# A graph layer with routed experts on one core: the gate computed from rows before their second normalisation, with other step numbers for the groups

## The chip, the core and the metric

The kernel runs on one core of a Trainium2 chip. A core has five engines that run side by side and meet at semaphores: TensorE (matmul and transpose, PE), VectorE (DVE), ScalarE (ACT), GpSimd (POOL) and SyncE (SP), which issues transfers. ACT, SP and POOL each have a queue of DMA transfers of their own. The metric is the device time of one execution in microseconds.

## The reference

6250 nodes with 256 features, 100000 edges sorted by destination, 8 experts of which each node uses 2:

```python
x = x + gnn(layernorm(x), ...)
x = x + ffn(layernorm(x))

# gnn: attention over the edges of each node, 4 heads of 64
e = leaky_relu(a_src[src] + a_dst[dst]); p = exp(e - m[dst])
out = segment_sum(p / denom[dst] * h_src[src]) + bias
out = layernorm(out) * ln_gamma + ln_beta
out = where(out > 0, out, prelu_w * out)

# ffn
gate_logits = x_flat @ Wg + bg + bias
topk_vals, topk_idx = top_k(gate_logits, 2); topk_w = softmax(topk_vals)
h = relu(x @ W1[e] + b1[e]); y = h @ W2[e] + b2[e]
out = sum of the two y, weighted with topk_w
```

All is in f32; where matmuls run in reduced parts, each operand is split into a high and a low part and three products are added.

## The kernel before

**Stages.** The rows are 49 tiles of 128 nodes. Stage 1 normalises x and writes a table of h_src. The edge stage gathers messages for 98 supersteps of 1024 edges and adds them up per node in `acc`. Each stage is a block of five engine programs and ends when all five are through. The last stage makes x1 from the sums, routes it, runs the experts and merges.

**Groups, chunks and blocks.** In the last stage the tiles form 7 groups of 7 tiles (TG = 7). Groups 0 and 1 (DIRECT = 2) are read from `acc` in SBUF, the others from sums_dram, to which SP stores them at the end of the edge stage. Four chunks hold 1, 2, 3 and 1 groups. When the rows of a chunk have been routed they lie in x_sorted, sorted by expert, and are worked off in blocks of 128 rows with one expert each: 21, 35, 49 and 21 blocks, 126 in all (chunk borders at block 21, 56 and 105). y_sorted takes the results; per tile, two gathers and a merge bring them back.

**What sets the order.** Every engine runs one hand-written loop `for n in range(STEPS)`. Group g does the piece of work with offset k at step n = START[g] + k (`stage_group(n, k)`); block b has step BLK0 + b. Engines work strictly in their own program order and wait at semaphores. Offsets before the change: 0 scale_sums, 1 add_bias, 2 to 4 statistics and roots of the first norm, 5 and 6 first_norm (ScalarE), 7 and 8 affine, 9 and 10 negative and positive part, 12 add_x, 14 to 16 statistics and roots of the second norm, 14 store_x1 (SP), 17 and 18 second_norm (ScalarE), 18 to 21 columns and gate (TensorE transposes a normalised tile, ScalarE copies it, TensorE multiplies with wg), 19 load_sums of group g + 3 (SP), 22 and 23 choose_first and choose_second, 24 shares and ranks, 25 places and, for the last group of a chunk, block_table (VectorE), 25 to 28 scatter (GpSimd, two indirect transfers per tile). rows_in_order(g) stands at ORDER_STEP[g], the merges at MERGE_STEP.

**In a block's step** b, TensorE runs first_layer(b+2), x_columns(b+3), hidden_columns(b+1), second_layer(b); ScalarE x_high(b+3), hidden_high(b+1), hidden(b+2), y_out_of_bank(b); VectorE x_low(b+3) and hidden_low(b+1), then the groups' work. x comes through two buffers (XB = 2). SP stores y(b), which needs the copy y_out_of_bank(b), then loads block b+5. fill_pads writes eight pads of 128 rows; it stands inside load_block of a chunk's first block and waits for table_ready.

**The gate.** wg has its row 0 subtracted and the biases in its first row, and the normalised tile has 1.0 in its first column, so that one product gives the logits. The bias parts (b2 in three bf16 pieces) are made at step 1 of the last stage and go through DRAM to bias_rows; ScalarE waits for their landing.

## Time and profile before

| what | us |
|---|---|
| median of 3 runs | 1960.81 |
| lowest and highest | 1958.96, 1960.92 |
| the profiled execution | 1957.28 |
| its span, first to last instruction | 1955.3 |
| TensorE busy | 1371.1 (70%) |
| VectorE busy | 1133.5 (58%) |
| GpSimd busy | 979.3 (50%) |
| ScalarE busy | 396.4 (20%) |
| granted TensorE clock, share of full speed | 0.844 |

Busy shares are averages over stages with different limits. A timeline row gives start, duration, engine (with q: its sequencer), line, operation, tiles written and read, count, and in brackets the idle time before with what ended it. "issue" is time in which the engine waited for nothing that the profile shows.

### The profile page before, as it was taken

Reading aid. Unit: us, or ns where it says so; the run is one execution under the profiler, and the core shown is the slowest. Engines: PE = TensorE matmul, PEld = TensorE weight load, DVE = VectorE, ACT = ScalarE, POOL = GpSimd, SP = SyncE. Lnnn points to the kernel's source line nnn. Section 1 sums busy time; section 2 is a strip of 40 time slices with the busy share of each in tenths; the row PEclk is TensorE's granted clock in tenths of the full one; section 3 lists DMA queues with packets and bytes.
Section 4 is the critical chain, followed back from the end, with each engine's and each line's share of the span. In section 5 each row is a group of like instructions: output and inputs, shape, how many; then the busy total and the mean of one; then the engine's idle time right before and its main releaser. Section 6 shows DMA issues by size and latency. Waiting matters only on the chain. (4 is left out here: it accounts for less than half of the span.)

```text
span 1955.3 us, 31611 instructions
## 1 busy us (share of the span) xinstructions
PE 1371.1 (70%) x7624; PEld 1096.2 (56%) x7625; DVE 1133.5 (58%) x2517; ACT 396.4 (20%) x1118; POOL 979.3 (50%) x1007
## 2 busy tenths in 40 slices
PE   0936656767668777787887830288587888999893
PEld 0724445555546556666666730167475676788783
DVE  6665555566566666676677745667575543333253
ACT  0810000000000000000000001144253443444341
POOL 0037777777777777777777700204324222410163
PEclk9966777887888888888899975589798899999897
DMA  5256555555555555555555554344345343432375
GB/s 170 91 190 169 153 140 150 161 158 152 142 152 161 160 150 150 145 159 158 148 138 156 148 161 178 119 101 120 112 125 148 106 125 103 141 107 89 102 223 151
DMA packets 182605, 279.17 MB, mean 143 GB/s; under 512 B 40852, under 2 KB 129173, under 8 KB 181676
## 3 DMA queue, kind: packets, MB, share of 16 engines
q0 software_dynamic: 51600, 134.71, 26.0%
q1 hardware_dynamic: 119202, 120.44, 19.4%
q10 hardware_dynamic: 11642, 22.37, 3.6%
q14 instruction: 120, 0.98, 0.2%
q8 instruction: 41, 0.67, 0.1%
HBM read 211.22 MB, written 70.48 MB: 144 GB/s over the span
## 5 line engine op out<-in xcount | busy, mean ns | idle before, releaser
L629 POOL DMA_INDIRECT msg<-h_src_table,idx x784 | 761.5, 971 | 247.6 <-issue 247.6
L849 PE MATMUL ps_agg<-msg,sel_e 128*128 128x260 f32 x2336 | 647.7, 443 | 74.4 <-DVE sel_e L747 74.4
L849 PEld LDWEIGHTS ps_agg<-msg,sel_e 128*128 128x128 f32 x2336 | 512.5, 223 | 188.7 <-DVE sel_e L747 93.0
L1103 POOL DMA_INDIRECT x_sorted<-xn,slot_i x98 | 109.4, 1116 | 319.7 <-DVE slot_i L1376 292.0
L723 DVE TENSOR_TENSOR msg<-msg,ps_w 128x2048 f32<-128x2048 f32 x98 | 223.3, 2278 | 0.3 <-ACT ps_w L639 0.3
L747 DVE SCALAR_TENSOR_TENSOR sel_e<-ps_col,block_base,dst_f 128x1024 f32<-128x1024 f32 x146 | 187.1, 1281 | 41.9 <-issue 41.9
L639 ACT ACTIVATE ps_w<-score 128x32 f32<-128x32 f32 x98 | 19.7, 201 | 901.4 <-DVE score L717 901.4
L826 PE MATMUL ps_tab<-node_parts,sel_n 128*128 x1168 | 51.8, 177 | 191.7 <-DVE sel_n L690 184.6
L1445 DVE TENSOR_TENSOR xTl<-ps_x,xTh 128x256 fp32r<-128x256 f32 x126 | 53.3, 423 | 225.5 <-ACT xTh L1198 225.4
L1121 POOL DMA_INDIRECT S<-y_sorted,slot_i x84 | 80.2, 955 | 205.2 <-DMA y_sorted<-yb 139.0
L690 DVE TENSOR_SCALAR sel_n<-row_b,node_id 128x1024 bf16<-128x1024 int16 x146 | 71.5, 512 | 171.7 <-issue 166.7
L1637 PE MATMUL ps_y<-w2h,hh 128*128 x504 | 158.6, 315 | 0.0
L826 PEld LDWEIGHTS ps_tab<-node_parts,sel_n 128*128 128x128 bf16 x1168 | 39.0, 98 | 209.1 <-issue 206.2
L1638 PE MATMUL ps_y<-w2l,hh 128*128 x504 | 145.4, 288 | 0.0
L1639 PE MATMUL ps_y<-w2h,hl 128*128 x504 | 144.7, 287 | 0.0
L1613 PE MATMUL ps_h<-w1h,xTh 128*128 x252 | 109.9, 436 | 41.3 <-DVE xTl L1445 20.8
L1637 PEld LDWEIGHTS ps_y<-w2h,hh 128*128 128x128 f32 x504 | 97.5, 193 | 15.7 <-issue 1.3
L1453 DVE TENSOR_TENSOR hl<-ps_t,hh 128x256 fp32r<-128x256 f32 x252 | 95.0, 418 | 16.9 <-ACT hh L1211 16.5
L1615 PE MATMUL ps_h<-w1h,xTl 128*128 x252 | 104.2, 413 | 0.0
L1614 PE MATMUL ps_h<-w1l,xTh 128*128 x252 | 104.0, 413 | 0.0
L1639 PEld LDWEIGHTS ps_y<-w2h,hl 128*128 128x128 f32 x504 | 98.5, 196 | 0.0
L1638 PEld LDWEIGHTS ps_y<-w2l,hh 128*128 128x128 f32 x504 | 98.2, 195 | 0.0
(197 smaller groups left out, 1788.3 us busy)
## 6 DMA issues: line engine op xcount, KB each, us to landing
row_b<-dst SPq DMA_DIRECT2D x98, 256.0 KB, 3.9
xb<-x_sorted SPq DMA_DIRECT2D x126, 128.0 KB
y_sorted<-yb SPq DMA_DIRECT2D x126, 128.0 KB
msg<-h_src_table,idx POOLq DMA_INDIRECT x784
h<-in_W ACTq DMA_DIRECT2D x32, 256.0 KB
w_dram<-w2s SPq DMA_DIRECT2D x32, 256.0 KB
h_src_table<-hs SPq DMA_DIRECT2D x7, 910.0 KB, 4.3
xs<-in_x SPq DMA_DIRECT2D x7, 896.0 KB, 5.9
```

The source lines that it names most:

```text
L629: nc.gpsimd.indirect_dma_start(out=msg[:, u, r, :], out_offset=None, in_=table, in_offset=bass.IndirectOffsetOnAxis(ap=idx[:, u, r:r + 1], ...
L723: nc.vector.tensor_tensor(h4, h4, ps_w[:, u % 2, 0:ET * HEADS].rearrange("p (r h) -> p r h", h=HEADS).unsqueeze(3) .to_broadcast([P, ET, H ...
L747: nc.vector.scalar_tensor_tensor(out=sel_e[:, slot, :, :], in0=ps_col[:, 0:P].unsqueeze(1).to_broadcast([P, ET, P]), scalar=block_base[:, ...
L849: m = nc.tensor.matmul(ps_agg[:, slot, 0:ROW], sel_e[:, slot, r, :], msg[:, u, r, :], start=r == 0, stop=r == ET - 1)
L1103: nc.gpsimd.indirect_dma_start(out=x_sorted[cc], out_offset=bass.IndirectOffsetOnAxis(ap=slot_i[:, q, t:t + 1], axis=0), in_=xn2[:, g % 2, ...
L1453: nc.vector.tensor_tensor(hl[:, b % 2, part], ps_t[:, v, 0:D], hh[:, b % 2, part].bitcast(F32), ALU.subtract).then_inc(hl_ready, 1)
L1613: nc.tensor.matmul(ps_h[:], high, w1h[:, e, k, :], start=k == 0, stop=False)
L1614: nc.tensor.matmul(ps_h[:], high, w1l[:, e, k, :], start=False, stop=False)
L1615: i = nc.tensor.matmul(ps_h[:], low, w1h[:, e, k, :], start=False, stop=k == KD - 1)
L1637: nc.tensor.matmul(ps_y[:, 0:D], high, w2h[:, e, m, :], start=False, stop=False)
L1638: nc.tensor.matmul(ps_y[:, 0:D], high, w2l[:, e, m, :], start=False, stop=False)
L1639: i = nc.tensor.matmul(ps_y[:, 0:D], low, w2h[:, e, m, :], start=False, stop=m == KH - 1)
```

## The change

The gate takes the logits from x1 itself: TensorE transposes S, the rows before their second normalisation, wg has its mean over the 256 rows subtracted, and VectorE multiplies the product with the row's 1/std and adds the biases. The columns of the mean-free wg make the mean of the row drop out. columns and gate move from offsets 18 to 21 to 15 to 18, second_norm to 18 and 19, choose_first to 20, choose_second and exponential to 21, shares and ranks to 23, places, table and scatter to 24. The mean of wg and the bias parts are made in stage 1. START and BLK0 are new: group 1 starts at 18 instead of 11, the first block's step is 34 instead of 28, so in steps of blocks groups 2 to 6 start at -7, 2, 11, 20, 29 (before -9, 0, 8, 17, 32). The sums leave on ScalarE's queue in the last stage. In a step, TensorE's gate and ranks stand behind second_layer, ScalarE's work for groups between the block's work and y_out_of_bank, and SP loads block b+4 before it stores y(b). fill_pads stands at offset 24 of a chunk's last group.

```diff
-START = [0, 11, 19, 28, 36, 45, 60]
-BLK0 = START[0] + 28
+START = [0, 18, 27, 36, 45, 54, 63]
+BLK0 = START[0] + 34
-ORDER_STEP = [37, 47, 49, 74, 75, 76, 90]
+ORDER_STEP = [36, 60, 62, 88, 89, 90, 95]
...
@@ stage 1, ScalarE @@
+                    act.dma_start(b2s[:], b2.rearrange("e (q c) -> (e q) c", c=16)).then_inc(b2_in, 16)
                     act.dma_start(rows[:], dst_row).then_inc(rows_in, 16)
...
+                    act.dma_start(wg_all[:], Wg.partition_broadcast(P)).then_inc(wg_in, 16)
+                    act.wait_ge(b2_ready, 1)
+                    for part in range(3):
+                        act.dma_start(b2_dram[part].rearrange("(p c) -> p c", c=16), bpart[:, part, :]).then_inc(b2_out, 16)
...
@@ stage 1, VectorE; the bias parts stand at its head @@
                     chunk_pairs(dve, statistics)
-                    dve.drain()
+                    dve.wait_ge(wg_in, 16)
+                    nc.vector.tensor_reduce(wg_mean[:], wg_all[:].rearrange("p d e -> p e d"), AX.X, ALU.add)
+                    dve.drain()
+                    nc.vector.tensor_scalar(wg_mean[:], wg_mean[:], 1.0 / D, None, ALU.mult)
                     inverse_root(nc, meanvar[:, :, 1], roots, root_i, rstd[:])
...
@@ edge stage, SP @@
-                    for g in range(DIRECT, GRP):
-                        sp.dma_start(sums_tiles[:, g * TG:(g + 1) * TG, :], acc[:, g * TG:(g + 1) * TG, :]).then_inc(sums_out[g], 16)
...
@@ last stage, SP @@
                 def load_sums(g):
                     if g >= 3:
                         sp.wait_ge(xn2_ready, TG * (g - 2))
+                        sp.wait_ge(xq_done, TG * (g - 2))
...
                     if k == 0:
-                        fill_pads(cc)
+                        sp.wait_ge(pads_out, 16 * NX * (cc + 1))
...
+                    g = stage_group(n, 24)
+                    if g in LAST_GROUP:
+                        fill_pads(CHUNK_OF_GROUP[g])
                     if n == BLK0 - 1:
-                        for b in range(XB + 3):
+                        for b in range(XB + 2):
                             load_block(b)
                     b = block_of(n)
                     if b is not None:
+                        if b + 2 + XB < NBLK:
+                            load_block(b + 2 + XB)
                         store_block(b)
-                        if b + 3 + XB < NBLK:
-                            load_block(b + 3 + XB)
...
@@ last stage, ScalarE @@
+                for g in range(DIRECT, GRP):
+                    act.dma_start(sums_tiles[:, g * TG:(g + 1) * TG, :], acc[:, g * TG:(g + 1) * TG, :]).then_inc(sums_out, 16)
...
                 def load_w2():
-                    for g in range(DIRECT, GRP):
-                        act.wait_ge(sums_out[g], 16)
+                    act.wait_ge(sums_out, 16 * (GRP - DIRECT))
                     act.wait_ge(scaled, DIRECT)
...
-                def load_biases():
-                    act.wait_ge(bpart_ready, 1)
...
-                    act.wait_ge(bpart_out, 48)
...
@@ last stage, VectorE @@
                     dve.wait_ge(logit_done, TG * (g + 1))
-                    nc.vector.tensor_copy(logit[:], ps_g[:, 0:TG * NX].rearrange("p (t e) -> p t e", e=NX))
+                    nc.vector.tensor_tensor(logit[:], ps_g[:, 0:TG * NX].rearrange("p (t e) -> p t e", e=NX), wide(rstd[:, 1, :]), ALU.mult)
+                    dve.drain()
+                    nc.vector.tensor_tensor(logit[:], logit[:], gate_b[:, 0, :].unsqueeze(1).to_broadcast([P, TG, NX]), ALU.add)
...
-                    if n == 1:
-                        prepare_weights()
+                    if n == 6:
+                        prepare_gate()
...
@@ last stage, TensorE, columns @@
-                        pe.wait_ge(xn2_ready, t + 1)
+                        if j == 0:
+                            x1_complete(pe, g)
...
-                            i = nc.tensor.transpose(ps_q[:, t % 2, k * P:(k + 1) * P], xn2[:, g % 2, j, k * P:(k + 1) * P], ident[:])
+                            i = nc.tensor.transpose(ps_q[:, t % 2, k * P:(k + 1) * P], S[:, g % 3, j, k * P:(k + 1) * P], ident[:])
```

Three places of the new order, as the instructions stand in a row on one engine.

ScalarE from the start of the last stage to the first block's x, before. L1139 to L1143 load small tensors, L1157 stores the bias parts, L1165 is first_norm, L1174 second_norm, L1182 columns, L1186 exponential:

```order
L1139 DMA hpre<-in_b 128x16
...
L1152 DMA w2h<-w_dram 128x4096 x2
L1152 DMA w2l<-w_dram 128x4096 x2
L1157 DMA b_dram<-bpart 128x16 x3
L1159 DMA bias_rows<-b_dram 3x2048
L1165 ACTIVATE S<-S,nmr,rstd 128x256 x14
L1174 ACTIVATE xn<-S,nmr,rstd 128x255 x7
L1182 COPY xTg<-ps_q 128x256 x7
L1186 ACTIVATE share<-gap 128x7
L1165 ACTIVATE S<-S,nmr,rstd 128x256 x7
L1198 CAST xTh<-ps_x 128x256
```

The same place in the changed kernel (L1160 stores the sums, L1178 is first_norm, L1195 columns, L1187 second_norm, L1211 x_high):

```order
L1160 DMA sums_dram<-acc 128x7x260 x5
L1161 DMA wg<-in_Wg 128x2x8
...
L1164 DMA bias_rows<-b_dram 3x2048
L1172 DMA w2h<-w_dram 128x4096 x2
L1172 DMA w2l<-w_dram 128x4096 x2
L1178 ACTIVATE S<-S,nmr,rstd 128x256 x7
L1195 COPY xTg<-ps_q 128x256 x7
L1187 ACTIVATE xn<-S,nmr,rstd 128x255 x7
L1199 ACTIVATE share<-gap 128x7
L1178 ACTIVATE S<-S,nmr,rstd 128x256 x11
L1211 CAST xTh<-ps_x 128x256
```

The stores of the bias parts are gone from in front of first_norm and the stores of the sums are new; the copies for the gate stand ahead of second_norm; and group 1's seven activations, which stood between group 0's first and second, stand behind group 0's exponential, with four of group 2.

VectorE between group 0's second roots (nmr) and its choice, before:

```order
L1306 SCALAR_TENSOR_TENSOR nmr<-meanvar,rstd 128x7
L1313 TENSOR_TENSOR S<-S,vec 128x7x256 x2
L1269 TENSOR_SCALAR rden<-S 128x28
L1271 RECIPROCAL rden<-rden 128x28
L1274 TENSOR_TENSOR S<-S,rden 128x7x256
L1317 SCALAR_TENSOR_TENSOR X<-S,vec 128x1792
L1285 TENSOR_TENSOR S<-S,vec 128x7x256
L1322 SCALAR_TENSOR_TENSOR S<-S,X 128x7x256
L1292 BN_STATS stats<-S 128x6 x4
L1344 COPY logit<-ps_g 128x56
```

And in the changed kernel:

```order
L1319 SCALAR_TENSOR_TENSOR nmr<-meanvar,rstd 128x7
L1298 TENSOR_TENSOR S<-S,vec 128x7x256
L1357 TENSOR_TENSOR logit<-ps_g,rstd 128x56
L1359 TENSOR_TENSOR logit<-logit,gate_b 128x56
L1344 TENSOR_REDUCE top<-logit 128x7
```

Six wide operations of groups 1 and 2 stood there; one, group 1's bias, is left, and the others stand behind group 0's block table.

SP in the steps of blocks 1 and 2 before, where load_sums(4) (L1005) falls; L1032 loads a block's x, after a register load, and L1037 stores y:

```order
L1037 DMA y_sorted<-yb 128x256
L991 TENSOR_LOAD btab
L992 ISA
L1032 DMA xb<-x_sorted 128x256
L1005 DMA S<-sums_dram 128x7x260
L1037 DMA y_sorted<-yb 128x256
L991 TENSOR_LOAD btab
L992 ISA
L1032 DMA xb<-x_sorted 128x256
```

In the changed kernel load_sums(4) (L1023) falls in the step of block 3:

```order
L1054 DMA y_sorted<-yb 128x256
L1023 DMA S<-sums_dram 128x7x260
L1008 TENSOR_LOAD btab
L1009 ISA
L1049 DMA xb<-x_sorted 128x256
L1054 DMA y_sorted<-yb 128x256
```

The load of a block's x now follows the load of sums directly, with the y store behind it. The eight pads stand at the same place of the steps of blocks 17, 44 and 53, and ahead of the first blocks for chunk 0.

## Rows read from the trace of the kernel before

**Rows 1.** The page, part 1: busy time, share of the span, instructions.

```profile
PE 1371.1 (70%) x7624; PEld 1096.2 (56%) x7625; DVE 1133.5 (58%) x2517; ACT 396.4 (20%) x1118; POOL 979.3 (50%) x1007
```

**Rows 2.** Busy by stretch, L1632 alone: PE (count), PEld (count), PEclk, DMA share, GB/s.

```profile
1283.00:1380.50 97.50, 4.83 (x17) 1.55 (x17) 0.95 0.45 121
1380.50:1408.50 28.00, 0.28 (x1) 0.09 (x1) 0.61 0.35 118
1408.50:1528.50 120.00, 5.39 (x19) 1.73 (x19) 0.91 0.47 134
1528.50:1673.00 144.50, 7.56 (x26) 2.38 (x26) 0.90 0.36 109
1673.00:1821.00 148.00, 10.56 (x38) 3.46 (x38) 1.00 0.36 108
1821.00:1838.00 17.00, 0.67 (x2) 0.19 (x2) 0.70 0.32 106
```

**Rows 3.** Timeline, 1144 to 1205, up to group 0's x1.

```profile
1144.12 7.23 SPq L621 DMA_DIRECT2D sums_dram<-acc  x5
...
1165.22 0.18 DVE L1269 TENSOR_SCALAR rden<-acc 128x28 f32<-128x28 f32 x1 [10.73 <-DMA vec<-in_prelu_w]
...
1171.10 2.56 DVE L1292 BATCH_NORM_STATS2 stats<-S 128x6 f32<-128x256 f32 x7
...
1174.38 0.17 DVE L78 TENSOR_SCALAR roots<-meanvar 128x7 f32<-128x7 f32 x1
...
1177.38 0.17 DVE L1306 SCALAR_TENSOR_TENSOR nmr<-meanvar,rstd 128x7 f32<-128x7 f32 x1
...
1190.85 3.55 ACT L1165 ACTIVATE S<-S,nmr,rstd 128x256 f32<-128x256 f32 x7 [60.48 <-DMA b_dram<-bpart]
...
1202.91 2.02 DVE L1328 TENSOR_TENSOR S<-S 128x1792 f32<-128x1792 f32 x1
```

**Rows 4.** The chain that ended last, single pieces: start, duration, what.

```profile
1171.90 18.61 DMA b_dram<-bpart
...
1300.85 6.15 DMA xb<-x_sorted
...
1829.60 2.10 DMA xb<-x_sorted
...
1889.98 4.02 DMA xb<-x_sorted
```

**Rows 5.** Timeline, 1224 to 1273: group 0's gate, choice, scatter, first block.

```profile
1224.55 1.88 PE L1577 MATMUL ps_g<-wg,xTg 128*128 128x8 f32 x8 [2.02 <-ACT xTg L1182]
...
1233.13 1.02 PE L1577 MATMUL ps_g<-wg,xTg 128*128 128x8 f32 x4 [0.46 <-ACT xTg L1182]
...
1235.34 0.20 DVE L1344 COPY logit<-ps_g 128x56 f32<-128x56 f32 x1
...
1248.53 1.02 POOL L1103 DMA_INDIRECT x_sorted<-xn,slot_i  x1 [96.63 <-DVE slot_i L1376]
...
1272.46 0.42 DVE L1445 TENSOR_TENSOR xTl<-ps_x,xTh 128x256 fp32r<-128x256 f32 x1 [15.11 <-ACT xTh L1198]
```

**Rows 6.** Timeline of VectorE in stage 1.

```profile
6.50 1.21 DVE L350 TENSOR_REDUCE lohi<-rows 98x1 f32<-98x1024 int32 x1
```

**Rows 7.** Tile X, 1232 to 1245: group 1's x, last line.

```profile
DMA to landing us min/median/max: 6.1/6.1/6.1
```

**Rows 8.** Timeline of SP's issues: sums; eight pads.

```profile
1295.66 0.66 SPq L1005 DMA_DIRECT2D S<-sums_dram  x1
...
1609.06 6.06 SPq L1020 DMA_DIRECT2D x_sorted<-vec  x8
```

**Rows 9.** Timeline of VectorE, 1640 to 1665: step 57 and the first merge of chunk 1.

```profile
1640.99 0.42 DVE L1445 TENSOR_TENSOR xTl<-ps_x,xTh 128x256 fp32r<-128x256 f32 x1 [2.19 <-ACT xTh L1198]
...
1647.13 0.16 DVE L1420 SCALAR_TENSOR_TENSOR btab<-col 128x1 int32<-128x1 f32 x1
...
1663.46 0.48 DVE L1460 SCALAR_TENSOR_TENSOR S<-S,wts 128x256 f32<-128x256 f32 x1 [8.27 <-DMA S<-y_sorted,slot_i]
```

More of the change, by code:

```diff
@@ L54 @@
 XB = 2
[L55 to L56 removed]
+START = [0, 18, 27, 36, 45, 54, 63]
+BLK0 = START[0] + 34
 MERGE_STEP = ([BLK0 + KBLK[0] + 3 + 3 * k for k in range(TG)] + [BLK0 + BASE[2] + 3 + 3 * k for k in range(2 * TG)]
               + [BLK0 + BASE[3] + 2 + 6 * k // 7 for k in range(3 * TG)] + [BLK0 + NBLK + 4 + k for k in range(TG)])
[L59 removed]
+ORDER_STEP = [36, 60, 62, 88, 89, 90, 95]
 STEPS = BLK0 + NBLK + TG + 8
[L61 to L62 removed]
+assert not any(START[g] + 19 < n < START[g] + 24 for n in ORDER_STEP for g in range(GRP))
+assert all(ORDER_STEP[g] > START[g] + 27 and ORDER_STEP[g] > START[LAST_GROUP[CHUNK_OF_GROUP[g]]] + 24 for g in range(GRP))
 assert TILES % CH == 0 and NSUP % SLOTS == 2 and GRP * TG == TILES == TG * sum(CHUNK_GROUPS)
@@ L1129, in _ @@
                     for part in range(4):
-                        g = stage_group(n, 25 + part)
+                        g = stage_group(n, 24 + part)
                         if g is not None:
@@ L1215, in _ @@
                         load_w2()
-                        load_biases()
-                    g = stage_group(n, 5)
-                    if g is not None:
-                        first_norm(g, 0, 4)
-                    g = stage_group(n, 6)
-                    if g is not None:
-                        first_norm(g, 4, TG)
-                    g = stage_group(n, 17)
-                    if g is not None:
-                        second_norm(g, 0, 4)
-                    g = stage_group(n, 18)
-                    if g is not None:
-                        second_norm(g, 4, TG)
-                    for part in range(4):
-                        g = stage_group(n, 18 + part)
-                        if g is not None:
-                            for j in range(2 * part, min(2 * part + 2, TG)):
-                                columns(g, j)
                     if n == BLK0 - 1:
@@ L1244, in _ @@
                             x_high(b + 3)
+                        if b + 2 < NBLK:
+                            hidden(b + 2)
                         if b + 1 < NBLK:
                             hidden_high(b + 1)
-                        if b + 2 < NBLK:
-                            hidden(b + 2)
-                        y_out_of_bank(b)
-                    g = stage_group(n, 23)
+                    g = stage_group(n, 5)
+                    if g is not None:
+                        first_norm(g, 0, 4)
+                    g = stage_group(n, 6)
+                    if g is not None:
+                        first_norm(g, 4, TG)
+                    for part in range(4):
+                        g = stage_group(n, 15 + part)
+                        if g is not None:
+                            for j in range(2 * part, min(2 * part + 2, TG)):
+                                columns(g, j)
+                    g = stage_group(n, 18)
+                    if g is not None:
+                        second_norm(g, 0, 4)
+                    g = stage_group(n, 19)
+                    if g is not None:
+                        second_norm(g, 4, TG)
+                    g = stage_group(n, 21)
                     if g is not None:
                         exponential(g)
+                    if b is not None:
+                        y_out_of_bank(b)
             @block.vector
@@ L1658, in _ @@
                             x_columns(b + 3)
-                    for part in range(4):
-                        g = stage_group(n, 18 + part)
-                        if g is not None:
-                            gate(g, 2 * part, min(2 * part + 2, TG))
                     if n == BLK0 - 1:
@@ L1675, in _ @@
                         second_layer(b)
+                    for part in range(4):
+                        g = stage_group(n, 15 + part)
+                        if g is not None:
+                            gate(g, 2 * part, min(2 * part + 2, TG))
+                    g = stage_group(n, 23)
+                    if g is not None:
+                        ranks(g)
 def kernel(**inputs):
```

70 lines of the change are left out of this document (32 added, 38 removed).

## The prediction

> **What bounds the kernel now.** I read the page's first part, then busy time by stretch with the counts of second-layer starts (L1632, one per block), the timeline of the gap before the first block, and single waits in the blocks. No engine is full over the span [rows 1]. The last stage starts at 1151.75 us and needs 131 us before the first second-layer matmul at 1283.1. The first normalisation of group 0 has its factors at 1177.55, but ScalarE starts it at 1190.85: it stands behind the bias parts, whose last store takes 18.61 to land [rows 3, 4]. Then VectorE handles groups 1 and 2 between the steps of group 0's gate, and its slots reach GpSimd only at 1248.53 [rows 5].
>
> In the blocks, 38 of them take 148.0 us with TensorE always busy: 3.9 us each is the floor. The first 17 take 97.5, the block behind the wait for groups 1 and 2 takes 28.0, the next 19 take 120.0, 26 more 144.5 and two around the last chunk's pads 17.0 [rows 2]. Floors would be 66.3, 3.9, 74.1, 101.4 and 7.8. The excess is VectorE's stage work, and waits for loads and gathers. I number the blocks from 0 and call the time of one block a step.
>
> **Stage 1: +3.1 us.** The bias parts (four small VectorE operations) move ahead of the first row; VectorE idles there anyway for weights. One more issue ahead of those weights shifts them by the 0.5 us of an issue. The new mean of the gate's weights is a reduction over 2048 elements, just before the factors on which all else waits. The 1024-element reduction takes 1.21 [rows 6], so twice that less a fixed part, 2.25, and 0.35 for the small multiply: 2.6. Bounds 2 and 5 (a strided read could be slower, or the extra 1 MB load late). The work behind is serial, so nothing absorbs it.
>
> **To the first normalisation: -23.4.** The five stores of sums leave SP's queue in the edge stage's last 7.23 us, when every other engine is through; they now leave ScalarE's queue in the new stage. The stage starts 7.2 earlier, at 1144.6. The four vectors no longer queue behind five stores of 128 x 7 x 260 floats, so add_bias of group 0 starts at about 1152 rather than 1165.2; 11.3 us of VectorE work later (12.4 before, less 1.1 for prepare_weights, now in VectorE's idle time at step 6) the factors stand at 1163.3. ScalarE is the later one: at step 2 it waits until all sums have landed. They took 17.3 us alone (the vectors, behind them, had landed by 1165.2); with the vectors and the 0.9 MB of x beside them I take 21, then 1.9 for four issues: 1167.5 on before's scale, against 1190.85 [rows 3]. Bounds 1164 and 1172.
>
> The Trainium skill ("DMA: Bandwidth & Descriptors", Issuing engines are not separate DMA queues) says that transfers of all issuing engines interleave on the same 16 DMA engines and that a second issuer saves sequencer time only. By it alone the vectors would still come with the end of the sums, the factors would stand at 1169.2 and the term would be -21.7.
>
> **From there to group 0's scatter: -19.7.** Before it takes 57.7 (1190.85 to 1248.53). Now: 14.1 to the end of add_x (as at 1204.93) [rows 3]; TensorE then transposes the raw rows at once, and the seven tiles' gate ends 11.0 later (9.6 from first to last gate matmul, as before from 1224.55 [rows 5]), which covers statistics (3.2), roots (3.2) and group 1's bias (2.1). Then choose_first 2.35 (2.05 and two multiplies for a copy), four statistics 1.45, choose_second 1.7, the rest of group 1's statistics 1.75, its roots 3.3, shares 0.75, places 1.4 and 0.2 to GpSimd. Sum 38.0.
>
> **From the scatter to the first block: +6.9.** Group 1 and 2 work that was done before now lies in the shadow of the 14 scatters. Before, VectorE idled 15.1 us there and took the first block's x at 1272.46, 23.9 after the scatter's start [rows 5]. Now between them: block table 3.75, five operations of 2.03 for group 1 (affine twice, negative, positive, add_x: 10.4 with gaps), scale 2.75, bias 2.1, statistics 3.2 and roots 3.3 for group 2, statistics 1.45, and a wait of 2.6 for X, whose load takes 6.1 [rows 7]. That is 29.6; group 2's four activations, which stand ahead of x_high, start when its roots are done at 28.1 and end at 30.3, so VectorE has the first block at 30.8.
>
> **Blocks 0 to 16: +4.0 (97.5 to 101.5).** Adding the stage steps by their rows (2.03 for a wide operation and 3.2 for roots [rows 3]) and 1.26 for a block's own three, VectorE has 82.6 of work before and 88.1 now: two affine steps and a root of groups 1 and 2 come in, one step of group 4 goes. The 15 of mismatch shrink, I take by 10.5 to 4.4: x_high and hidden now stand ahead of the normalisations on ScalarE, and TensorE's gate behind the second layer. In return SP's order costs: load_sums now precedes load_block(b+4), not b+5, and its condition, second_norm at offset 18 and 19, is fulfilled in the very step. Before, the sums left at 1295.66, a step ahead of the next load, which still took 6.15 [rows 4, 8]. Now load and sums go out together, 0.5 apart, about 3.6 after the second layer's start, where TensorE wants the block 3.1 after it. Bounds per case 0.5 (they share the engines) and 6 (strict queue); VectorE's own lag hides some: 4.5. Two of the three cases (groups 1 to 3) lie here: 9.0.
>
> **The 28 us block: 0.** Group 2's places come at block 17 rather than 16, but the loads stop at block 21 either way, and the scatter chain is the same.
>
> **Blocks 18 to 62: -8.** The first 19 have 102.4 of VectorE work in steps that overlap three groups, 6 of mismatch, and one more sums case: 112.9 against 120.0. The other 26: floor 101.4; 6.6 for gate matmuls of groups 5 and 6; merges 4 (gathers behind scatters: before, one such wait was 8.27 [rows 9], now group 6's scatters are over before chunk 1's merges begin); 3 for the exponential ahead of the y copy; and the pads. These moved from the first load of a chunk (b = 51, 100) to offset 24 of its last group (b = 44, 53), where SP waits for table_ready. VectorE's step starts at 1640.99 and the table ends at 1647.29 [rows 9]; 0.7 to the first issue, eight issues 6.1 [rows 8], 0.5, then the load's 2.1 [rows 4]: 15.7 after the step's start, where TensorE wants it 3.0 after: 12.6 each, and 1.8 for matmuls after the idle time, since two such steps ran at a granted clock of 0.70 [rows 2], between the levels of 1.2 and 2.4 GHz. 28.8 for both. Sum 143.8 against 144.5.
>
> **The last chunk's pads: -9.2.** Two steps took 17.0, floor 7.8 [rows 2].
>
> **The end: +3.** In the steps with merges (107 to 124) SP now issues load_x1 and store_sum, 0.43 each, ahead of the next load. That load had 3.9 to land and took 4.02 in the worst case shown [rows 4], so up to 0.86 a step is uncovered: bounds 0 and 15; I take 3, as most loads are faster.
>
> **Sum.** +3.1 -23.4 -19.7 +6.9 +4.0 -8 -9.2 +3 = -43.3. On the profiled execution's 1957.28: 1914.0. The median of the runs shown is 3.5 higher: 1917.
>
> **The rivals.**
> *SP's waits stay hidden.* If load and sums share the engines (0.5 a case, -12), merges cost nothing (-3) and the exponential nothing (-3): 1899. For it: VectorE is behind in those steps anyway. Against: 6.15 for a load behind sums that had a step's start.
>
> *The y copy arrives late.* ScalarE's stage work now precedes y_out_of_bank. SP stores y, then loads the next block, so a late copy delays a load. Seven activations take 3.55 [rows 3]; a group adds 2.05, 1.55, 2.45 and 1.55 for the four norm steps, 0.8 in each of three steps with columns, and 1.5 for the exponential: 11.5, some 58 for five groups. In cadence the load has 1.7 to spare, so I put nothing in the sum beyond the exponential. If half of it arrives: 1945.
>
> *Slower than before.* The same place at full price, 58 and more: 1975. It decides at 44 of the 58, three quarters; it would need the load's spare time to be gone already in most steps, which the 6.15 load allows near transfers of groups, but the 38 blocks at 3.9 speak against.
>
> *Nothing gained.* The blocks could return the early start if groups 1 and 2 set the wait in absolute time. They don't: their VectorE steps stand behind the blocks' own in program order. Within 0.2% of before only by chance of other losses.
>
> **How the numbers follow.** Forecast 1917 (1903 to 1931): 0.50. SP hidden, 1899 (1890 to 1903): 0.20; still lower 0.07. Late copies, 1931 to 1944: 0.12; above that but faster 0.03. Within 0.2%, which is about what a measurement can tell from no change: 0.03. Slower: 0.05. Range 1890 to 1944, with 0.18 outside. Faster 0.92.
>
> **What would show it.** In the changed kernel: first normalisation about 20 us (19.4 with stage 1) earlier, no wait for b_dram in front; GpSimd's first scatter some 40 earlier; first block's x 33 earlier; a 28 us block still there; two blocks of about 16 near 44 and 53, behind SP's eight pads; blocks 4, 13 and 22 late behind sums; no long one near 61 and 101. Wrong if the pads or sums cost nothing, or if periods near group work exceed those of before.

## The result, and the profile after

The changed kernel takes 1916.43 us (median of 4 runs, 1909.89 to 1920.15), the kernel before beside it 1960.87: ratio 0.9768, 95% interval 0.9738 to 0.9798. The forecast was 1917 (1890 to 1944). Its profiled execution took 1909.89 us, span 1908.2, against a span of 1955.3 before: 47.1 less, where the sum of the prediction was 43.3 less. That they agree is in part luck: terms missed in both directions.

The page's first part, which answers to [rows 1]:

```profile
PE 1366.2 (72%) x7624; PEld 1093.2 (57%) x7625; DVE 1142.6 (60%) x2526; ACT 401.4 (21%) x1118; POOL 984.1 (52%) x1007
```

The work is the same within 10 us on each engine. The time lies in waits. Busy time by stretch, L1641 alone (the first matmul of a second layer, L1632 before; columns as in [rows 2]), now cut at blocks 0, 17, 18, 37, 63, 101, 103 and 125:

```profile
1258.00:1351.80 93.80, 5.06 (x17) 1.57 (x17) 0.93 0.46 126
1351.80:1378.20 26.40, 0.28 (x1) 0.09 (x1) 0.66 0.37 126
1378.20:1485.40 107.20, 5.61 (x19) 1.74 (x19) 0.94 0.49 135
1485.40:1633.30 147.90, 7.55 (x26) 2.37 (x26) 0.90 0.44 132
1633.30:1780.00 146.70, 10.56 (x38) 3.44 (x38) 1.00 0.33 103
1780.00:1787.70 7.70, 0.56 (x2) 0.18 (x2) 1.00 0.27 83
1787.70:1875.30 87.60, 6.11 (x22) 1.99 (x22) 1.00 0.62 181
```

The 26.4 us block is still there, the two slow blocks near 101 are gone (7.7 for two, 17.0 before), and the 26 blocks of the fourth stretch take longer than before (144.5).

The timeline of the head, in the order of time, first VectorE in stage 1, then ScalarE's queue and the three engines up to the first block:

```profile
42.88 3.80 DVE L400 TENSOR_REDUCE wg_mean<-wg_all 128x8 f32<-128x2048 f32 x1
...
50.30 0.21 DVE L404 SCALAR_TENSOR_TENSOR nmr<-meanvar,rstd 128x49 f32<-128x49 f32 x1
...
1151.13 12.16 ACTq L1160 DMA_DIRECT2D sums_dram<-acc  x5
...
1161.82 0.18 DVE L1282 TENSOR_SCALAR rden<-acc 128x28 f32<-128x28 f32 x1 [7.95 <-DMA vec<-in_prelu_w]
...
1172.99 0.17 DVE L1319 SCALAR_TENSOR_TENSOR nmr<-meanvar,rstd 128x7 f32<-128x7 f32 x1
...
1174.69 3.54 ACT L1178 ACTIVATE S<-S,nmr,rstd 128x256 f32<-128x256 f32 x7 [37.72 <-issue]
...
1212.20 1.02 POOL L1123 DMA_INDIRECT x_sorted<-xn,slot_i  x1 [60.91 <-DVE slot_i L1391]
...
1243.47 0.43 DVE L1460 TENSOR_TENSOR xTl<-ps_x,xTh 128x256 fp32r<-128x256 f32 x1 [2.32 <-ACT xTh L1211]
```

The wait for b_dram in front of the first normalisation [rows 3] is gone. The new mean takes 3.80 us. The first scatter starts 36.3 us earlier than before [rows 5], the first block's x 29.0.

The ledger of the profiled executions, in us, beside the prediction's terms. The block stretches are taken between exact starts of second layers; the windows shown are cut a little rounder.

| Stretch | Predicted | Measured |
|---|---|---|
| Stage 1 (factors at 50.30) | +3.1 | +4.4 |
| Edge stage, same code | not in the sum | +2.3 |
| To the first normalisation | -23.4 | -22.8 |
| To group 0's scatter (37.5 long) | -19.7 | -20.2 |
| Scatter to first x (31.3) | +6.9 | +7.3 |
| First x to block 0's second layer | not in the sum | +3.9 |
| Blocks 0 to 16 | +4.0 | -3.8 |
| The long block | 0 | -1.6 |
| Blocks 18 to 36; 37 to 62 | -7.1; -0.7 (as -8) | -12.9; +3.3 |
| 38 blocks at the floor | 0 | -1.5 |
| Last chunk's pads | -9.2 | -9.5 |
| The end; behind the last block | +3; none | +2.2; +1.8 |
| Sum | -43.3 | -47.1 |

Now the two places with the worst steps. At block 44 the step takes 18.2 us, at 53 19.5. SP issues the eight pads, and TensorE has three waits (timelines of SP and of PE, put in order of time):

```profile
1529.84 6.56 SPq L1038 DMA_DIRECT2D x_sorted<-vec  x8
...
1585.25 7.31 SPq L1038 DMA_DIRECT2D x_sorted<-vec  x8
1593.52 0.35 SPq L1049 DMA_DIRECT2D xb<-x_sorted  x1
```

```profile
1529.53 1.85 PE L1586 MATMUL ps_g<-wg,xTg 128*128 128x8 f32 x8 [5.04 <-DVE btab L1435]
...
1539.33 0.69 PE L1608 MATMUL ps_x<-ident,xb 128*128 128x128 f32 x2 [4.55 <-DMA xb<-x_sorted]
...
1595.75 0.69 PE L1608 MATMUL ps_x<-ident,xb 128*128 128x128 f32 x2 [14.79 <-DMA xb<-x_sorted]
```

Two are the block load behind SP's pads, as predicted. The load itself is not slow: issued at 1593.52, it lands 2.2 us later. The first wait is not in the prediction: TensorE's gate of the next group waits for VectorE's block table. Groups start nine steps apart, so offset 15 of one (its gate) and offset 24 of the one ahead (its places and table) are the same step. In the source, `gate` waits for `slot_ready` and `table_ready` of that group, since gate and places use one PSUM tile, `ps_g`. The Trainium skill (PSUM — Partial Sum Buffer, PSUM bank collisions raise a hardware error) says that two engines must not use one bank at once, even at different addresses; no run here shows a collision, and none was tried without the wait.

### The profile page after: what moved, and what is told of

It is laid out like the page before. It is cut to its first block and busy times, and to the rows that moved or that the text cites. A ratio compares the mean times of both kernels' runs of the same rounds, so it can differ in the third digit from the quotient of the medians.

```text
span 1908.2 us, 31591 instructions
## 1 busy us (share of the span) xinstructions
PE 1366.2 (72%) x7624; PEld 1093.2 (57%) x7625; DVE 1142.6 (60%) x2526; ACT 401.4 (21%) x1118; POOL 984.1 (52%) x1007
## 5 line engine op out<-in xcount | busy, mean ns | idle before, releaser
L658 ACT ACTIVATE ps_w<-score 128x32 f32<-128x32 f32 x98 | 19.7, 201 | 903.2 <-DVE score L736 903.2
L1622 PE MATMUL ps_h<-w1h,xTh 128*128 x252 | 105.7, 419 | 15.9 <-DVE xTl L1460 14.7
```

Source lines behind the costliest of these rows:

```text
L1622: nc.tensor.matmul(ps_h[:], high, w1h[:, e, k, :], start=k == 0, stop=False)
```

## The experiments

A time is the median, a ratio is to the kernel before on the same chip, with its 95% interval. Steps are numbered by block, the time from one second layer's start to the next. `...` marks what is left out.

### SP's queue: pads and sums

**e1_pads_old.** The pads back in the load of a chunk's first block.

```diff
                     if k == 0:
+                        fill_pads(cc)
                         sp.wait_ge(pads_out, 16 * NX * (cc + 1))
...
-                    g = stage_group(n, 24)
-                    if g in LAST_GROUP:
-                        fill_pads(CHUNK_OF_GROUP[g])
```

> The changed kernel with one thing undone: the eight pads of a chunk are issued again by the load of its first block, as before the change. In the changed kernel blocks 44 and 53 take 18.2 and 19.5 us and the blocks behind them 6.9 and 4.8, together 33.8 over four steps of 3.9. My theory (these are SP's pads, with the next load behind them): all 33.8 go, two waits of 9.4 come back near blocks 52 and 101 (17.0 for two blocks before, less 7.8), so 14 to 16 us faster than the changed kernel, ratio to the kernel before 0.969. Rival (the long steps are VectorE's places and block table for the group, pads or not): 44 and 53 keep more than 12 each, and the whole is slower than the changed kernel by the waits that come back, ratio 0.98 or above.

Measured: 1914.09 us, ratio 0.9741 (0.9717 to 0.9764), 5 us below the changed kernel by the ratios, within both intervals. In the trace blocks 44 and 45 take 18.6 (25.1 in the changed kernel), 51 to 53 take 21.4 (27.9), and the two near 101 take 16.8 (7.7): -6.5, -6.5, +9.1. Chunk 0's pads go back too: they stand in front of block 0 again, which comes 50.6 us after the first scatter and not 45.8. Neither theory holds in full. Of the excess at 44 a part is not the pads'.

**e2_pads_pairs.** Two pads a step, in SP's idle time.

```diff
                             load_block(b + 2 + XB)
+                        for part in range(4):
+                            g = stage_group(n, 25 + part)
+                            if g in LAST_GROUP and CHUNK_OF_GROUP[g] >= 2:
+                                fill_pads(CHUNK_OF_GROUP[g], range(2 * part, 2 * part + 2))
                         store_block(b)
```

> The changed kernel with the pads of the two last chunks issued two in a step, over the four steps behind the table, between the step's block load and the wait for its y, where SP has nothing else to do. Theory (what costs is only the place in SP's order, 6.1 us for eight issues behind a wait for VectorE's table): the 33.8 us of excess near blocks 44 and 53 fall to under 5, and none comes back at 52 and 101: about 30 us faster than the changed kernel, ratio to the kernel before 0.962. Rival (the writes of the pads themselves, a MB in 6 us, disturb the loads): half of it stays.

Measured: 1894.44 us, ratio 0.965 (0.963 to 0.967): 23 us faster than the changed kernel, not 30. Windows of L1645 (the same matmul) at blocks 44 and 45, and at 51 to 53:

```profile
1525.10:1544.00 18.90, 0.67 (x2) 0.19 (x2) 0.73 0.38 129
1565.60:1577.70 12.10, 0.83 (x3) 0.27 (x3) 1.00 0.23 77
```

The second place is clean: three blocks in 12.1 where the changed kernel has 27.9, so the whole excess there was SP's order. The first keeps 11 us over the floor. The rival (the writes disturb) has no room at the second place. Pairs spread the writes as well as the issues, so this run alone does not part the two; the block load that landed in 2.2 us right behind eight writes, in the changed kernel, does. This is what is left at the first:

```profile
1532.11 1.85 PE L1590 MATMUL ps_g<-wg,xTg 128*128 128x8 f32 x8 [5.04 <-DVE btab L1439]
```

The gate's wait, still 5.04, with nothing of SP's behind it.

**e3_sums_late.** The sums behind the step's block load.

```diff
-                    g = stage_group(n, 19)
-                    if g is not None and g + 3 < GRP:
-                        load_sums(g + 3)
...
                         load_block(b + 2 + XB)
+                    g = stage_group(n, 19)
+                    if g is not None and g + 3 < GRP:
+                        load_sums(g + 3)
```

> The changed kernel with the load of a group's sums issued behind the step's block load instead of ahead of it, nothing else. In the changed kernel the steps into blocks 4, 13 and 22 take 9.5, 9.6 and 9.7 us and those behind them 5.3, 5.2 and 5.9. Theory (the block load stands behind the sums on SP's queue, both the wait for the second normalisation and the transfer): about 5 each go, 15 in all, ratio to the kernel before 0.969. Rival (the three steps are late because VectorE's work for a group piles up there, whatever SP does): they stay above 8, and the gain is under 4 us.

In the changed kernel these rows of SP and PE show the first case:

```profile
1275.42 0.38 SPq L1023 DMA_DIRECT2D S<-sums_dram  x1
1276.31 0.34 SPq L1049 DMA_DIRECT2D xb<-x_sorted  x1
```

```profile
1280.67 0.69 PE L1608 MATMUL ps_x<-ident,xb 128*128 128x128 f32 x2 [2.01 <-DMA xb<-x_sorted]
```

Measured: 1907.02 us, ratio 0.9704 (0.9681 to 0.9727), 12.5 below the changed kernel by the ratios. The three steps fall from 9.5, 9.6 and 9.6 to 7.3, 4.6 and 4.9 (windows of L1641):

```profile
1273.80:1281.10 7.30, 0.28 (x1) 0.09 (x1) 0.90 0.57 171
1326.10:1330.70 4.60, 0.28 (x1) 0.09 (x1) 1.00 0.41 101
1395.30:1400.20 4.90, 0.28 (x1) 0.09 (x1) 1.00 0.36 77
```

That is 11.9 for three, 4.0 a case, where the prediction took 4.5 between bounds of 0.5 and 6. The rival falls. But part of it comes back in the steps behind, as those into 6 and 7 (4.0 and 4.1, now 6.5 and 5.4): blocks 0 to 16, with two of the cases, are only 2.7 shorter in this trace, and 3.4 shorter in e4's than in e2's.

**e4_both.** e2 and e3 together.

> Both moves of SP's queue at once, pads in pairs and sums behind the block load. Theory (the two costs lie in different steps, so they add): 45 us faster than the changed kernel, ratio to the kernel before 0.954. Rival (later waits take over what is freed): less than 35.

Measured: 1884.74 us, ratio 0.9604 (0.9579 to 0.963): 32 us below the changed kernel, 23 and 12.5 being the two alone. Within the intervals they add (35.5); 45 was too much because the two single forecasts, 30 and 15, were. By the bound on record, less than 35, the rival holds; the intervals do not part it from plain addition of the two measured gains.

### The gate and the group ahead of it

**e5_gate_step.** Columns and gate of groups 1 to 6 one step later, on ScalarE and TensorE.

```diff
+            def gate_group(n, part):
+                g = stage_group(n, 15 + part)
+                return g if g == 0 else stage_group(n, 16 + part) or None
...
-                        g = stage_group(n, 15 + part)
+                        g = gate_group(n, part)
```

> The changed kernel with columns and gate of groups 1 to 6 one step later (offsets 16 to 19, not 15 to 18). New theory, from the traces: group g starts 9 steps before g + 1, so the gate of g + 1 at offset 15 falls in the very step in which VectorE makes the places of g at offset 24, and TensorE waits there, in front of the next first layer (5.04 us behind the block table in the run with pads in pairs; steps of 8.5, 6.7 and 6.7 us into blocks 9, 27 and 36). One step later it waits for nothing: 9, 27 and 36 lose 3.5, 1.6 and 1.6, and the step into block 45 little, as SP's pads stand behind the same table there: 7 us faster than the changed kernel, ratio to the kernel before 0.9735. Rival (VectorE's work for two groups fills these steps whatever TensorE does): no step changes by over 1 us.

Measured: 1920.10 us, ratio 0.9774 (0.9749 to 0.9799): no gain. Yet each step named did change: 9, 27 and 36 take 4.5, 4.3 and 4.3 (8.5, 6.7, 6.7), and block 0 comes 3.5 earlier after the scatter. The steps into 19 (9.0 for 6.3), 39 (11.2 for 6.9) and 46 (9.0 for 6.9) grew; the last two are 6.4 of the 10.6 us by which blocks 37 to 62 became longer. At 39 VectorE waits for a gather of chunk 0's merge (timelines of DVE and POOL):

```profile
1489.56 0.48 DVE L1479 SCALAR_TENSOR_TENSOR back<-back,wts 128x256 f32<-128x256 f32 x1 [5.38 <-DMA back<-y_sorted,slot_i]
```

```profile
1482.21 2.81 POOL L1127 DMA_INDIRECT x_sorted<-xn,slot_i  x1 [0.30 <-issue]
1485.32 0.98 POOL L1145 DMA_INDIRECT back<-y_sorted,slot_i  x1 [0.31 <-issue]
```

The gather stands behind group 4's scatters on GpSimd's queue: here a removed wait turned into another one.

**e6_three.** e4 and e5 together.

> Pads in pairs, sums behind the block load, and the gate one step later, all three. Theory: with the pads gone from the step into block 45 the gate's wait is what is left of it (12.8 us with the first two moves), so here the gate's step is worth 8 there and 6 elsewhere: 14 below the 1884.7 of both moves of SP's queue, ratio to the kernel before 0.953. Rival: VectorE's places, table and second normalisation's steps fill that step alone, and it stays above 10, ratio 0.958 or more.

Measured: 1882.66 us, ratio 0.9573 (0.9551 to 0.9595): 6 below e4 by the ratios, within the intervals, not 14. The step into 45 fell to 4.3 from 12.8, which ends that rival, but the steps into 30, 39, 42, 46 and 55 stand at 9.8, 11.5, 7.1, 7.1 and 7.3, most of them steps with a merge.

**e9_late_merges.** e6 with the merges of chunks 0 and 1 where blocks run at the floor.

```diff
-MERGE_STEP = ([BLK0 + KBLK[0] + 3 + 3 * k for k in range(TG)] + [BLK0 + BASE[2] + 3 + 3 * k for k in range(2 * TG)]
+MERGE_STEP = ([BLK0 + BASE[2] + 3 + 2 * k for k in range(TG)] + [BLK0 + BASE[2] + 17 + 12 * k // 5 for k in range(2 * TG)]
```

> All three moves (pads in pairs, sums behind the block load, gate a step later) and the merges of chunks 0 and 1 moved to blocks 59 to 104, where a block takes 3.9 us and VectorE and GpSimd have time to spare. With the three moves the steps into blocks 30, 39, 42 and 55 take 9.8, 11.5, 7.1 and 7.3 us; at 39 VectorE waits 5.40 for a gather that stands behind six scatters on GpSimd's queue. Theory (this wait took back what the gate's step gave): these four fall by 5, 6, 2 and 2, the later stretch stays at 3.9 a block: 15 below 1882.7, ratio to the kernel before 0.950. Rival (the steps are full of VectorE's group work, the gather only comes last in them): less than 5, ratio 0.955 or more.

Measured: 1868.26 us, ratio 0.9522 (0.9497 to 0.9547): 10 us below e6 by the ratios. (The medians are 14.4 apart, but stand on two chips.) That is less than the 15 expected and more than the rival's 5. The four steps are 4.9, 4.9, 5.3 and 6.0. Windows of L1649, cut at blocks 0, 17, 18, 37, 63 and 101:

```profile
1255.00:1339.40 84.40, 4.72 (x17) 1.54 (x17) 1.00 0.52 140
1339.40:1365.80 26.40, 0.28 (x1) 0.09 (x1) 0.67 0.38 127
1365.80:1462.20 96.40, 5.39 (x19) 1.72 (x19) 0.98 0.46 125
1462.20:1583.60 121.40, 7.34 (x26) 2.37 (x26) 0.97 0.46 140
1583.60:1735.10 151.50, 10.57 (x38) 3.45 (x38) 1.00 0.43 128
```

The 26 blocks that took 147.9 take 121.4, at a granted clock of 0.97 of 2.4 GHz rather than 0.90; the 38 that carry the merges take 151.5 (146.7 in the changed kernel). This is the fastest kernel of the study, 2.5% below the changed one by the ratios.

**e12_merges_old_gate.** e9 with the gate back at offset 15: what the gate's wait costs once nothing else takes its place.

> The same with the gate at its place in the changed kernel (offset 15): pads in pairs, sums behind the block load, merges late. Theory (the gate's wait for places and table of the group ahead costs 4, 2.4, 2.4 and 8 at blocks 9, 27, 36 and 45, and nothing takes it back once the merges are away): 14 us slower than with the gate's step, ratio 0.957. Rival (VectorE's work is what bounds these steps): within 4 us of it.

Measured: 1887.38 us, ratio 0.9624 (0.9595 to 0.9653): 19.1 slower than e9, on the same chip. TensorE's waits from block 0 to 62 (waited for: us in total, times, longest), the two kinds that e9 has not or hardly has, and e9's one:

```profile
PE ps_g L1590 <- DVE btab L1439: 10.5, 2, 5.4
PE ps_g L1590 <- DVE slot_i L1395: 4.4, 3, 1.7
```

```profile
PE ps_g L1594 <- DVE btab L1443: 1.1, 1, 1.1
```

The steps into 9, 27, 36 and 45 are 9.8, 6.7, 6.7 and 13.9 against 4.3 each, of which e9 returns 4.2 in the step into 46, and block 0 comes 3.3 later after the scatter. 15.8 and 3.3 make 19.1. (The two profiled executions are 17.0 apart; other steps differ by a few us both ways.) Late merges without the gate's step gain nothing (ratio 0.9624 against e4's 0.9604), the gate's step without late merges some 2 to 6, both together 16. For the gate's step the traces show why: with early merges the gather's wait took its place, with late ones nothing does. For the late merges it is something else. Against e4, blocks 18 to 62 are 9.8 shorter in this trace although the gate's waits are there, and blocks 63 to 125, where the merges now stand, are 7.9 longer. In e9 these blocks are longer by about as much (7.7), but blocks 0 to 62 are 22.8 shorter.

### ScalarE's order

**e7_y_first.** The copy of y ahead of the group work, as before the change.

```diff
                             hidden_high(b + 1)
+                        y_out_of_bank(b)
                     g = stage_group(n, 5)
...
-                    if b is not None:
-                        y_out_of_bank(b)
```

> The changed kernel with ScalarE's copy of y ahead of its group work in a step, as before the change. This is the prediction's rival of the late y copy, put to the test. By my theory (SP's store and load have the time to spare) it changes nothing beyond 3 us: ratio to the kernel before 0.975 to 0.978. By the rival the copies behind group work delay SP, and their return to the front gains 10 us and more: ratio 0.971 or less. It may also cost a little, since a copy that waits for TensorE's y holds up the group's work.

Measured: 1935.62 us, ratio 0.9843 (0.9818 to 0.9869): 15 us slower than the changed kernel by the ratios. The theory and the rival were wrong, the rival even in sign; the expectation's last sentence had the direction and called it little. The first 17 blocks take 102.6 (93.8), the 19 behind the long one 116.0 (107.2), the next 26 154.8 (147.9). From 1258 to 1390 the waits of TensorE have a line that the changed kernel has not:

```profile
PE ps_g L1585 <- ACT xTg L1195: 6.6, 7, 2.2
```

TensorE's gate now stands behind the second layer. With y first, ScalarE waits for that second layer before it makes the gate's columns, so TensorE ends the layer and finds no columns. With y last they are ready.

### The head

**e8_before_head.** The kernel before, with the stores of sums on ScalarE's queue and the bias parts in stage 1 (their code as in the change's diff), nothing of the gate.

```diff
-                    for g in range(DIRECT, GRP):
-                        sp.dma_start(sums_tiles[:, g * TG:(g + 1) * TG, :], ...).then_inc(sums_out[g], 16)
...
+                for g in range(DIRECT, GRP):
+                    act.dma_start(sums_tiles[:, g * TG:(g + 1) * TG, :], ...).then_inc(sums_out, 16)
...
-                        load_biases()
```

> The kernel before with the head of the change alone: the bias parts made in the first stage, the five stores of sums from ScalarE's queue at the start of the last stage, the load of bias rows without a wait for them. The gate and all orders stay as before, and no mean of the gate's weights is made. My theory: the first normalisation of group 0 starts 20 to 23 us earlier than 1190.85 on the same scale, and almost all of it stays to the end, as the blocks follow it: ratio 0.989 to 0.991. Rival (nothing gained: GpSimd's scatters and later waits take it up, and the gain was in the gate's order): the first scatter moves by under 10 and the ratio is 0.995 or more.

Measured: 1951.80 us, ratio 0.9924 (0.9899 to 0.995), 14.9 us below the kernel before, with the expected ratio just inside the interval. On the scale of the stage's start the first normalisation comes 16.8 earlier, the first second layer 17.0 and the end 13.6. So most of the head's gain stays, and "nothing gained" falls. Why 16.8 and not more (timeline of DVE and ACT):

```profile
1152.58 0.43 DVE L745 TENSOR_TENSOR acc<-acc,ps_agg  x1 [3.08 <-PE ps_agg L862]
...
1175.97 0.18 DVE L1527 TENSOR_TENSOR wg<-wg 128x16 f32<-128x16 f32 x1 [6.92 <-DMA gate_b<-in_gbias]
```

```profile
1182.96 3.55 ACT L1171 ACTIVATE S<-S,nmr,rstd 128x256 f32<-128x256 f32 x7 [43.68 <-DVE nmr L1311]
```

`prepare_weights` stands at step 1 here, ahead of the statistics, and its weights now come behind the sums: 6.92 of idle time. The changed kernel has this work at step 6, and its head is worth 22.8 on the same scale: the 6.0 between them is about that idle time.

**e11_head.** Two tries at the changed kernel's head.

```diff
-                    nc.vector.tensor_reduce(wg_mean[:], wg_all[:].rearrange("p d e -> p e d"), AX.X, ALU.add)
...
                     nc.vector.tensor_scalar(block_base[:], node_id[:], node_id[:, 0:1], None, ALU.subtract)
+                    nc.vector.tensor_reduce(wg_mean[:], wg_all[:].rearrange("p d e -> p e d"), AX.X, ALU.add)
...
-                load_x(0)
                 for n in range(STEPS):
+                    if n == 2:
+                        sp.wait_ge(sums_out, 16 * (GRP - DIRECT))
+                        load_x(0)
```

> The changed kernel with two moves ahead of its first normalisation: the mean of the gate's weights behind the factors of stage 1 (VectorE waits 2.89 us there for ScalarE), and the load of x for group 0 behind the stores of sums. Theory: the factors of stage 1 come 4.0 earlier, of which 3 stay, as 4 us of work go into 2.9 of idle time; in the last stage the four vectors land 7.5 after its start, not 10.6, and the sums after 19, not 21.6, so the first normalisation starts 20.5 to 21.5 behind the stage's start rather than 23.6. Together 5 us, ratio to the kernel before 0.974. Rival (the vectors share engines with the sums alone, x is no part of it): the first normalisation stays at 23.5 behind the stage's start.

Measured: 1921.41 us, ratio 0.978 (0.9748 to 0.9813): no gain. Half of it worked: the first factors stand at 45.8 and stage 1's first tile comes 3.3 earlier, the sums land 19.7 after the first issue (21.6), and the first normalisation starts 21.9 behind the stage's first issue (23.6). The vectors still land 10.1 after their issue, so x was not what slowed them. But x itself:

```profile
1169.88 0.39 SPq L1029 DMA_DIRECT2D S<-in_x  x1
```

```profile
  DVE S L1344: 11.1, 1
DMA to landing us min/median/max: 25.1/25.1/25.1
```

(The second fence is the tile view of that load: who waited for it, and from issue to landing.) It leaves with the four loads of second-layer weights and needs 25.1 us, and VectorE waits 11.1 for it before TensorE may transpose. The first scatter comes 8.4 later than in the changed kernel. In the changed kernel, issued beside the stores of sums, the same load took 12.4. This agrees with the Trainium skill (DMA: Bandwidth & Descriptors, Issuing engines are not separate DMA queues), by which transfers of different issuers share the same engines. The sums fit it too: their last store landed after 21.6 with x beside them, after 19.7 here. The reading that I gave it in the prediction does not hold: the small vectors, from another issuer, landed after 10.6 us and did not wait for the end of the sums at 21.6. (The figure there, 1169.2, took that end at 13.3 after the stage's start, where I otherwise had 21.)

**e10_best.** e9 with both moves of e11.

> All moves together: pads in pairs, sums behind the block load, gate a step later, merges late, the mean of the gate's weights behind the factors of stage 1, x for group 0 behind the stores of sums. Theory: the two moves ahead of the blocks add 5 to the others' gain, as the blocks follow their start: 1863, ratio to the kernel before 0.9475. Rival (the blocks wait for groups 1 and 2, whose chain is the same): no difference from the kernel without the two.

Measured: 1874.62 us, ratio 0.9545 (0.9518 to 0.9572), 6.4 above e9's median on the same chip, with intervals that overlap; in the traces block 0 comes 6.7 later than in e9. The move of x costs more than both gain. The mean's move was not run by itself. In e11's trace it is worth 3.3 us at stage 1's first tile and 2.5 at the edge stage's first gather.

## Why the prediction was right, and where it was not

**The head and group 0 were read rightly.** First normalisation 23.6 after the stage's start (22.9 predicted), 37.5 to the scatter (38.0), 31.3 from there to the first x (30.8). These came from adding rows in each engine's order, with the later engine deciding at each meeting. One detail missed: the vectors landed at 10.6, not 7.4. It was hidden, since ScalarE's sums and issues (21.6 and 1.9) ended 1.5 behind the factors. On the clock of the whole execution the first normalisation came 16.2 earlier, the scatter 36.3 and the first x 29.0, not about 20, 40 and 33: stage 1 took 1.3 more than forecast and the edge stage, outside the sum, 2.3. (The 19.4 in the prediction's last paragraph does not follow from its terms, which give 20.3.)

**Stage 1: the reduction's size.** 3.80, not 2.25; inside the bounds, on the side that I had named (a strided read). I took twice the contiguous 1024-element row; here 2048 elements stand 32 bytes apart. No run tells the stride from the length.

**The prologue, +3.9, was not in the sum.** Group 1's offset 15 falls in the step ahead of block 0. TensorE makes its gate for the first two tiles there, after ScalarE's normalisations and copies (timeline):

```profile
1251.01 1.59 ACT L1178 ACTIVATE S<-S,nmr,rstd 128x256 f32<-128x256 f32 x3
...
1252.49 0.63 ACT L1195 COPY xTg<-ps_q 128x256 f32<-128x256 f32 x2
```

```profile
1252.95 1.03 PE L1586 MATMUL ps_g<-wg,xTg 128*128 128x8 f32 x8 [2.51 <-issue]
```

The profile names no releaser for this 2.51, but the runs part it: block 0's second layer follows the first x by 10.6 to 11.2 us in the four kernels with the gate a step later, and by 13.0 to 16.6 in the eight with the gate at offset 15 (10.6 before the change). I ended VectorE's chain at the first x and took the rest as it was.

**Blocks 0 to 16, +4.0 forecast, -3.8 measured.** The step that failed is VectorE's work, forecast to grow from 82.6 to 88.1. VectorE alone in this stretch, before, in the changed kernel and in e7 (windows, columns: VectorE busy and count, granted clock, DMA share, GB/s):

```profile
1283.00:1380.50 97.50, 73.29 (x229) 0.95 0.45 121
```

```profile
1258.00:1351.80 93.80, 72.25 (x221) 0.93 0.46 126
```

```profile
1258.50:1361.10 102.60, 72.36 (x221) 0.92 0.42 115
```

Gaps of up to 0.15 us between its instructions add 8.3 before and 8.9 now: 81.7 and 81.2 of work. Twelve wide operations lie in the stretch before and twelve now. Group 2's two affine steps come in, as I said, but two of group 4's go, not one: its offsets 7 and 8 stood at blocks 15 and 16 and stand at 18 and 19. Group 2's places go to block 17. The rest, VectorE's waits for ScalarE, is 12.7 where mismatch and sums together were put at 13.4. That this agrees is partly luck, as the two sums cases are worth about 3 in this stretch (e3, e4) and not 9.0.

I carried the y copy behind the group work only as a rival that costs. In the changed kernel it is a gain: with the copy in front (e7) VectorE's work is the same and the stretch takes 102.6, 8.8 more, and the whole kernel 15 more. So the rival of late copies was wrong in sign there. No run has the late copy with the gate ahead of the second layer, as before the change.

**Blocks 18 to 36, -7.1 forecast, -12.9 measured.** The same term: I had 102.4 of VectorE work, the trace has 95.7 (84.9 busy and 10.8 of short gaps). And before the change VectorE waited here for gathers of chunk 0's merges, for which I had no term. The wait before, then in the changed kernel (us in total, times, longest):

```profile
DVE back L1460 <- DMA back<-y_sorted,slot_i: 11.7, 2, 10.1
```

```profile
DVE back L1475 <- DMA back<-y_sorted,slot_i: 1.0, 1, 1.0
```

**Blocks 37 to 62, -0.7 forecast, +3.3 measured.** I named the place and gave 28.8 to SP's pads. Their removal takes 22.1 off this stretch in e2's trace, 15.8 of it at blocks 51 to 53 and 6.2 at 44 and 45. The rest at block 44 is the gate's wait for the table, which I should have found: I had worked out when the table ends for SP and did not ask who else waits for it. By e12 the gate's waits cost 19 in all, but only in a kernel from which the other waits are gone; in the changed kernel as it stands their removal gains nothing (e5).

**The others.** The long block stayed; the last chunk's pads gave 9.5 (9.2); the end cost 2.2 (3). The rival *SP's waits stay hidden* fell by e3 and e2, *Nothing gained* by e8. *Slower* had its place in the y copies and fell with them.

**What stays open.** The profiled executions differ in the edge stage by more than some of these terms (below), so terms under 3 us outside the last stage are not settled. The 18 steps from block 107 to 125 took 69.8 before and between 71.8 and 77.2 in the twelve later kernels with the changed order there (74.8 in e5, 72.2 in the changed kernel), with no pattern that I could name, so the +3 of the end is in the right place but its size is not settled. The gate's wait was moved, not taken away; a PSUM tile of its own for the gate was not tried. Nor was group 0's new order undone by itself: e8 keeps 14.9 of the gain without it, and its terms, -20.2 and +7.3, rest on the traces.

## What to carry to other kernels

When an operation is moved in a hand-written order, list for each wait inside it what stands in the same step of the other pipelines: start distance 9 and offsets 24 and 15 meet in one step, and no diff shows that. In an in-order engine the place of a waiting copy cuts both ways: ask not only who gets it late, but who stands behind its wait. And when a removed wait gains nothing, look in the trace where its step's gain went back before giving it up: the gate's step was worth 2 to 6 us with early merges and 19 with late ones.

## What the runs showed of the hardware

The edge stage has the same gathers and sums in all these kernels, and the time from stage 1's factors to its last accumulation was between 1098.1 us (the kernel before) and 1107.0 (e8) in 14 profiled executions. So a change of under 9 us in this stage cannot be read from one execution of each kernel, and e8's span was only 4.7 shorter than before's where the medians are 13.6 apart. The stages behind repeat far better: the scatter follows the first normalisation by 37.5 to 37.6 us in all kernels with the changed gate's order, but for the two that moved x.

Eight issues of pads took 6.56 and 7.31 us of SP's time, and TensorE idled for 14.79 before the transposes of the block whose load stood behind the second of them. The load itself landed in 2.2 us, and the same bytes issued in pairs (e2) left three blocks there at 12.1 us, where the floor is 11.7: on this queue, which all blocks pass, the pads cost by the time that their issues hold it, not by their bytes.
